# Projections, splits, first stack transfers and ternary signs of the keep-choice attention moved into the routed layer before it

## What was changed

`KeepFront` holds the parts, the stack of batch 0 and the signals of the work that is begun early; the routed layer 1 takes it as `guest`. At tile 36 PE projects q and k of batch 0 into the free up banks, ScalarE takes the high parts, VectorE the rests, GpSimd the mid and low parts. The stacks are split in a first group (two of eight head pairs, 16 KB for each transfer) and a second (six, 48 KB). The first group of batch 0 is issued in layer 1, by SyncE for q and by ScalarE for k; the second group at the start of layer 2, by SyncE alone. Later batches issue both groups, 48 transfers in all. The signs are made by VectorE in layer 1.

```diff
+GROUPS = (range(0, 2), range(2, KT))
+    def mid_part(self, pool, i):
+        pool.wait_ge(self["rest"].sem, self["rest"].at(0, i + 1))
+        pool.tensor_copy(self.parts[:, i, 1, :], self.rest[:, i, :]).then_inc(self["mid"].sem, 1)
+
+    def low_part(self, pool, i):
+        pool.wait_ge(self["mid"].sem, self["mid"].at(0, i + 1))
+        pool.tensor_tensor(self.parts[:, i, 2, :], self.rest[:, i, :], self.parts[:, i, 1, :], ALU.subtract)\
+            .then_inc(self["low"].sem, 1)
...
+    def load(self, queue, b, i, first, stack, halves=(0, 1)):
+
+        n = 2 * b + i
+        queue.wait_ge(self["ones_rows"].sem, self["ones_rows"].at(0, n + 1))
+        queue.wait_ge(self["low"].sem, self["low"].at(0, n + 1))
+        pairs = GROUPS[0 if first else 1]
+        for h in halves:
+            at = h * HALF + pairs.start * KHD
+            for r, part in enumerate((Q_PARTS, K_PARTS)[i]):
+                to = h * HALF + r * KHD
+                queue.dma_start(stack[to:to + KHD, i, pairs.start:pairs.stop, :],
+                                self.parts[at:at + len(pairs) * KHD, i, "hml".index(part), :])\
+                    .then_inc(self["loaded_first" if first else "loaded"].sem, 16)
...
 # routed layer, PE
+                    if guest and n == 15:
+                        guest.weight_total(pe, aux[:, 0:2])
+                    if guest and n == N:
+                        pe.wait_ge(L["product"].sem, L["product"].at(0, N - 1))
+                        pe.wait_ge(L["nx_xn"].sem, L["nx_xn"].at(0, 1))
+                        guest.project(pe, 0, psg[:, 0, :])
+                        guest.project(pe, 1, psu[:, 0, :])
...
 # routed layer, ScalarE
+                    if guest and n == N:
+                        guest.high_part(act, 0, psg[:, 0, :])
+                        guest.high_part(act, 1, psu[:, 0, :])
+                    if guest and n == N + 2:
+                        guest.load(act, 0, 1, True, guest.stack, (0,))
...
+                    if guest and n == N + 8:
+                        guest.load(act, 0, 1, True, guest.stack, (1,))
...
 # routed layer, VectorE
+                    if guest and n == 13:
+                        guest.weight_sums(dve)
+                    if guest and n == 17:
+                        guest.weight_scale(dve, aux[:, 0:2])
+                    if guest and n in (18, 20):
+                        guest.weight_signs(dve, (n - 18) // 2)
+                    if guest and n in (N, N + 1):
+                        guest.rest_part(dve, n - N, (psg, psu)[n - N][:, 0, :])
                     if normed(n, 3) is not None:
                         nx.keep(dve, normed(n, 3))
...
 # routed layer, GpSimd
                 for b in range(inner):
                     nx.rstd(pool, b)
+                    if guest and b == 0:
+                        for i in range(2):
+                            guest.mid_part(pool, i)
+                            guest.low_part(pool, i)
...
+                    if guest:
+                        guest.load(sync, 0, 0, True, guest.stack)
...
 # attention layer, ScalarE's high part of batch b
             if b:
+                act.wait_ge(L["loaded_first"].sem, L["loaded_first"].at(0, 16 * 24 * b))
                 act.wait_ge(L["loaded"].sem, L["loaded"].at(0, 16 * 24 * b))
...
 # attention layer, PE's first score step
-            if j == 0 and s == 0:
-                pe.wait_ge(L["loaded"].sem, L["loaded"].at(0, 16 * 24 * (b + 1)))
+            if j < 2 and s == 0:
+                loaded = L["loaded" if j else "loaded_first"]
+                pe.wait_ge(loaded.sem, loaded.at(0, 16 * 24 * (b + 1)))
...
 # attention layer, SyncE
-                for b in range(B):
+                begun.load(sync, 0, 0, False, stacks[0])
+                begun.load(sync, 0, 1, False, stacks[0])
+                for b in range(1, B):
                     for i in range(2):
-                        if b or i == 0:
-                            load_stacks(sync, b, i)
+                        begun.load(sync, b, i, True, stacks[b])
+                        begun.load(sync, b, i, False, stacks[b])
                 load_masks(sync)
```

More of the change, by code:

```diff
@@ L41, with __init__ @@
 class Layer:
-    def __init__(self, nc, name, core, groups, weights_later=False, **signals):
+    def __init__(self, nc, name, core, groups, weights_later=False, begun=None, **signals):
         self.nc, self.name, self.core = nc, name, core
@@ L51, in __init__ @@
             self.signals[key] = Signal(sem, per)
+        if begun:
+            self.sems += [signal.sem for signal in begun.signals.values()]
+            self.signals.update(begun.signals)
         for eng in (nc.tensor, nc.scalar, nc.vector, nc.gpsimd):
@@ L81, in __init__ @@
         self.x, self.xn, self.weights, self.landed, self.columns = x, xn, weights, landed, columns
-        self.spent = []
+        self.spent, self.front = [], None
     def clear_spent(self, nc):
@@ L610, with __init__, __getitem__, sb @@
 BEHIND = 14
-def routed_ffn(nc, core, name, group, E, routed, shared, gated, inner, last_in, load=None):
+KH, KHD = 16, 8
+KJ, KG = 4, 4
+KEPT, RECENT = 391, 64
+DROPPED = S - KEPT
+OLD = S - RECENT
+KT = KH // 2
+GROUPS = (range(0, 2), range(2, KT))
+HALF = P // 2
+Q_PARTS, K_PARTS = "hhmhlm", "hmhlhm"
+MASK_ROW = len(Q_PARTS) * KHD
+SHIFT_ROW = MASK_ROW + 1
+STEPS = ((3, (0,)), (3, (1,)), (2, (0,)), (2, (1,)), (1, (0, 1)), (0, (0, 1)))
+SPB = KJ * len(STEPS)
+LAG = 12
+class KeepFront:
+    SIGNALS = dict(ones_rows=2 * B, front=2 * B, high=2 * B, rest=2 * B, mid=2 * B, low=2 * B, loaded_first=16 * 24 * B,
+                   loaded=16 * 24 * B, rowsum=2, total=1, gamma=2, scaled=2, rounded=2, clipped=2)
+    SCALE = float(KHD) ** -0.5
+    def __init__(self, nc, core):
+        self.core, self.ctx = core, ExitStack()
+        self.signals = {key: Signal(nc.alloc_semaphore(f"keep_{key}"), per) for key, per in self.SIGNALS.items()}
+        self.parts, self.rest = self.sb(nc, "parts", [P, 2, 3, S], BF16), self.sb(nc, "rest", [P, 2, S])
+        self.stack = self.sb(nc, "stack", [P, 2, KT, S], BF16)
+        self.rowsum, self.gamma = self.sb(nc, "rowsum", [P, 2]), self.sb(nc, "gamma", [P, 2])
+        self.signs = [core.w("bitffn", "w1"), core.w("bitffn", "w2")]
+        self.magic = 1.5 * 2.0 ** 23
+    def __getitem__(self, key):
+        return self.signals[key]
+    def sb(self, nc, key, shape, dt=F32):
+        return self.ctx.enter_context(nc.sbuf_tensor(f"keep_{key}", shape, dt))
+    def project(self, pe, i, bank):
+        pe.matmul(bank, self.core.w("keep", ("wq", "wk")[i]), self.core.xn[:, 0:S], start=True, stop=True)\
+            .then_inc(self["front"].sem, 1)
+    def high_part(self, act, i, bank):
+        act.wait_ge(self["front"].sem, self["front"].at(0, i + 1))
+        act.activation(self.parts[:, i, 0, :], bank, ACT.Copy, scale=(-self.SCALE, 1.0)[i]).then_inc(self["high"].sem, 1)
+    def rest_part(self, dve, i, bank):
+        dve.wait_ge(self["high"].sem, self["high"].at(0, i + 1))
+        dve.scalar_tensor_tensor(out=self.rest[:, i, :], in0=bank, scalar=(-self.SCALE, 1.0)[i],
+                                 in1=self.parts[:, i, 0, :], op0=ALU.mult, op1=ALU.subtract).then_inc(self["rest"].sem, 1)
+    def mid_part(self, pool, i):
[5 more added lines that the diff above has]
+            .then_inc(self["low"].sem, 1)
+    def fill_ones(self, pool, i):
+        pool.tensor_copy(self.stack[:, i, :, :].bitcast(F32), self.core.w("const", ("q_ones", "k_ones")[i]).unsqueeze(2)
+                         .to_broadcast([P, KT, S // 2])).then_inc(self["ones_rows"].sem, 1)
+    def load(self, queue, b, i, first, stack, halves=(0, 1)):
[10 more added lines that the diff above has]
+                    .then_inc(self["loaded_first" if first else "loaded"].sem, 16)
+    def weight_sums(self, dve):
+        for i, m in enumerate(self.signs):
+            dve.tensor_reduce(self.rowsum[:, i:i + 1], m, AX.X, ALU.add, apply_absolute_value=True)\
+                .then_inc(self["rowsum"].sem, 1)
+    def weight_total(self, pe, bank):
+        pe.wait_ge(self["rowsum"].sem, self["rowsum"].at(0, 2))
+        pe.matmul(bank, self.core.w("norm", "ones"), self.rowsum[:, :], start=True, stop=True, skip_group_check=True)\
+            .then_inc(self["total"].sem, 1)
+    def weight_scale(self, dve, bank):
+        dve.wait_ge(self["total"].sem, self["total"].at(0, 1))
+        dve.tensor_scalar(self.gamma[:, :], bank, 1.0 / (DFF * D), 1e-5, ALU.mult, ALU.add).then_inc(self["gamma"].sem, 1)
+        dve.wait_ge(self["gamma"].sem, self["gamma"].at(0, 1))
+        dve.reciprocal(self.gamma[:, :], self.gamma[:, :]).then_inc(self["gamma"].sem, 1)
+    def weight_signs(self, dve, i):
+        m = self.signs[i]
+        dve.wait_ge(self["gamma"].sem, self["gamma"].at(0, 2))
+        dve.tensor_scalar(m, m, self.gamma[:, i:i + 1], None, ALU.mult).then_inc(self["scaled"].sem, 1)
+        dve.wait_ge(self["scaled"].sem, self["scaled"].at(0, i + 1))
```

(101 more changed lines are left out.)

## The computation

```python
x = x + _L0_attn_a_ref(_layernorm(x), ...)          # layer 0
x = x + _L0_ffn_ref(_layernorm(x), ...)             # layer 1, routed
x = x + _L0_attn_b_ref(_layernorm(x), ...)          # layer 2, keep-choice attention
...
def _L0_ffn_ref(x, Wr, Wg, Wu, Wd, Sg, Su, Sd):
    shared = jax.nn.silu(xf @ Sg) * (xf @ Su) @ Sd
    probs = jax.nn.softmax(xf @ Wr, axis=-1)
    topk_p, topk_i = jax.lax.top_k(probs, K)
    ...
        y = jax.nn.silu(xf @ wg) * (xf @ wu) @ wd
        return (acc + y * c[:, None], None)
...
# layer 2 forms q and k with x @ w_attn, scores all pairs causally, adds up how much weight
# each key gets, drops the least used old keys of each head, and attends to those kept
def _quantize(W):                                   # layers 5 and 7
    gamma = jnp.mean(jnp.abs(W))
    return jnp.clip(jnp.round(W / (gamma + EPS)), -1.0, 1.0)
```

## The kernel as it stood

| what | value |
|---|---|
| measured time | 2607.51 us |
| profiled execution: its own time, its span | 2612.94 us, 2611.2 us |
| PE busy | 2225.1 us (85%) |
| DVE busy | 1703.9 us (65%) |
| ACT busy | 1216.5 us (47%) |
| POOL busy | 699.1 us (27%) |
| 445 to 490 us (routed layer): PE busy | 44.90 of 45.00 us |
| 531 to 547 us (start of layer 2): PE busy | 0.19 of 16.00 us |
| 547 to 692 us (score steps): PE, DVE, ACT busy | 106.09, 123.01, 123.12 of 145.00 us |

### Its profile

The page is one execution under the profiler, slowest core; times in us unless marked ns, Lnnn a source line. Parts: engine busy times, 40 slices in busy tenths (PEclk is TensorE's granted clock), DMA queues, the critical chain, the costliest instruction groups (busy, mean ns, idle before and its releaser), DMA issues. The chain is left out here.

```text
span 2611.2 us, 30132 instructions
## 1 busy us (share of the span) xinstructions
PE 2225.1 (85%) x9848; PEld 923.0 (35%) x9888; DVE 1703.9 (65%) x2464; ACT 1216.5 (47%) x2420; POOL 699.1 (27%) x658
## 2 busy tenths in 40 slices
PE   8999999947469989787998779988878988878877
PEld 2333224312122224354454234433324436533332
DVE  5666665568877745653463664569995446569995
ACT  4655663258557853221342225346655422246653
POOL 1111110042211110121100010049981013149882
PEclk9999999979889989897866889999999999999989
DMA  3000000033000010000000000022220000012220
GB/s 162 1 1 1 1 1 1 1 49 50 1 2 1 1 59 38 1 1 1 0 1 1 1 0 1 0 74 98 87 69 1 0 1 2 1 62 94 93 78 17
DMA packets 24281, 68.64 MB, mean 26 GB/s; under 512 B 2816, under 2 KB 9024, under 8 KB 23360
## 3 DMA queue, kind: packets, MB, share of 16 engines
q1 hardware_dynamic: 23264, 65.94, 8.2%
q10 hardware_dynamic: 864, 0.79, 0.3%
HBM read 58.78 MB, written 1.57 MB: 23 GB/s over the span
## 5 line engine op out<-in xcount | busy, mean ns | idle before, releaser
L3816 POOL TENSOR_TENSOR l_drive<-l_du,l_bsb 128x1024 f32<-128x1024 f32 x126 | 296.4, 2374 | 41.4 <-DVE l_du L3717 26.3
L3568 DVE TENSOR_TENSOR_SCAN l_state<-l_decay,l_drive 128x1024 f32<-128x1024 f32 x128 | 289.9, 2278 | 10.0 <-ACT l_decay L3509 9.3
L3398 PE MATMUL l_py<-l_state,w_const 128*128 128x512 f32 x512 | 256.9, 628 | 41.5 <-DVE l_state L3576 29.8
L241 POOL TENSOR_TENSOR l_nx_small<-l_nx_small,w_norm 128x4 f32<-128x4 f32 x50 | 53.4, 1068 | 866.4 <-DVE l_nx_small L234 866.4
L403 ACT ACTIVATE l_probs<-l_psp,l_stats 128x512 f32<-128x512 f32 x256 | 173.1, 683 | 147.1 <-DVE l_stats L413 147.1
L3509 ACT ACTIVATE l_decay<-l_delta,l_a 128x511 f32<-128x511 f32 x256 | 164.9, 680 | 119.8 <-DVE l_state L3568 119.6
L1324 DVE TENSOR_REDUCE l_tops<-l_ring 128x2 f32<-128x1024 f32 x128 | 151.5, 1220 | 45.6 <-PE l_ring L1315 45.2
L411 DVE TENSOR_REDUCE l_stats<-l_psp 128x2 f32<-128x1024 f32 x128 | 156.1, 1219 | 29.3 <-PE l_psp L363 28.9
L760 DVE SCALAR_TENSOR_TENSOR l_product<-l_psu,w_gated,l_first 128x512 f32<-128x512 f32 x104 | 78.0, 750 | 131.8 <-ACT l_first L734 131.5
L1396 ACT ACTIVATE l_shared<-l_ring 128x512 f32<-128x512 f32 x256 | 139.0, 598 | 46.1 <-PE l_ring L1386 45.9
L3398 PEld LDWEIGHTS l_py<-l_state,w_const 128*128 128x128 f32 x512 | 100.3, 200 | 153.8 <-issue 87.1
(11 more groups left out here) (623 smaller groups left out, 4242.5 us busy)
## 6 DMA issues: line engine op xcount, KB each, us to landing
l_bsb<-l_rows SPq DMA_DIRECT2D x64, 512.0 KB, 3.7
l_csb<-l_rows SPq DMA_DIRECT2D x32, 256.0 KB, 3.1
l_stack<-l_parts SPq DMA_DIRECT2D x84, 64.0 KB
w_gated<-in_gated SPq DMA_DIRECT2D x1, 3297.5 KB, 10.3
w_mha<-in_mha SPq DMA_DIRECT2D x1, 2568.5 KB, 11.4
w_ssm<-in_ssm SPq DMA_DIRECT2D x2, 1171.0 KB, 14.3
w_moe<-in_moe SPq DMA_DIRECT2D x1, 2248.0 KB, 18.3
w_const<-in_const SPq DMA_DIRECT2D x1, 1131.0 KB, 13.6
```

The costliest lines, as they stand in the source:

```text
L3398: mm = pe.matmul(py[:, t, :], eye, state[:, k % STATES, t, :], start=False, stop=k % NS == NS - 1, skip_group_check=True)
L3568: dve.tensor_tensor_scan(state[:, k % STATES, :, :].rearrange("p t s -> p (t s)"), decay[:, k % 2, :, :].rearrange("p t s -> p (t s)"), dr ...
L3816: pool.tensor_tensor(drive[:, k % RING, :, :], du[:, :, :], bsb[:, k // 2 % RING, k % 2, :].unsqueeze(1).to_broadcast([P, CT, S]), ALU.mult)\
```

## A guess before measuring

A chain of latency and transfers, not an engine, was taken to bound the kernel at the layer boundary. A gain of 12.5 us minus about 3 given back led to 2598 us, range 2590 to 2610.

## Measured

The kernel needs nearly the same time, 0.22% less.

The change takes 2603.48 us (median of 14 runs, 2598.15 to 2607.97) against 2608.78 us before (14 runs, 2603.94 to 2615.31): the ratio is 0.9978, 95% interval 0.9968 to 0.9988, so 5.3 us or 0.2% faster. The profiled execution took 2607.97 us with a span of 2605.8 us.

What follows compares the result with a forecast made beforehand.

Steps and rivals of the forecast that it cites:

- what bounded the boundary: Between the routed layer's last update (515.27) and first score matmul (546.81): latency and transfers bind, no engine; 17.07 us waiting for stacks.
- the price in the routed layer: Routed layer ends 4 us later: four projection matmuls, 2.2 us, and the second batch's inverse root behind four GpSimd passes.
- the high part of batch 1: ScalarE's high part for the second batch, at 553.23 before, comes 12 to 13 us earlier, after transfers landing near 540.5.
- what later batches give back: Later batches issue 48 transfers instead of 24: high parts 38.5 us apart against 37.46, 1 us on each of two intervals.
- The rival that did not come: Small transfers hold the queue 0.92 us like 64 KB ones: intervals grow 14 us, about 2625 us; chance of slower 0.15.

## Afterwards

### Why the prediction was right in direction and too large in size

The forecast was 2598 us, a gain of 9.5, in a range of 2590 to 2610; the time is 2603.5, a gain of 5.3 (ratio 0.9978, 0.9968 to 0.9988). The chances named were 0.55 for faster, 0.30 for within 0.3% and 0.15 for slower; a gain of 0.2% is the middle case, not the one held likeliest.

**Main cause.** The transfers that delayed the first scores moved out of the gap between the layers, which brought ScalarE's next high part forward by 13.64 us in the profiled execution, from 553.23 to 539.59. The same change splits the stacks of every later batch into 48 transfers instead of 24, and that takes about 5.5 us back. With the early start kept and the later batches' 24 transfers put back, the kernel took 2597.9 us instead of 2603.5. With the split alone, put into the old kernel, it took 2614.6 us against 2609.2 (1.0025, 1.0012 to 1.0038). The traces show where the time goes: with the change 11.58 us of the 13.64 were lost again before the choice of keys began, at 696.07; with the later batches' 24 transfers put back 2.98 of 14.22 were, and the choice began at 686.89. So not all of the 11.58 us is the split's, and these two executions overstate it: the one traced of the change lies 4.5 us above its median, the other 4.9 below.

**Right: what bounded the boundary.** The forecast said that a chain of transfers, and no engine, set the 31.5 us between the routed layer's last update and the first scores. The first scores went from 546.81 to 522.10, and three score steps ran before the stop.

**Right: the price in the routed layer.** It was put at 4 us, for four projection matmuls and for an inverse root behind four GpSimd passes. The last update moved from 515.27 to 519.55, 4.28 us. The root moved from 498.38 to 502.69 behind passes of 0.61, 1.16, 0.61 and 1.16 us.

**Right: the high part of batch 1.** It was expected 12 to 13 us earlier and came 13.64 earlier, at 539.59 instead of the 540.5 worked out. In part that is luck. The forecast gave batch 0's remaining transfers 17 to 18 us by the rate of 64 KB transfers, 66 to 71 GB/s. What took the time were their 24 issues, from 520.57 to 537.56, 0.71 us each; in batch 1 the issues of 16 KB and of 48 KB followed each other equally fast, so the bytes did not set the pace.

**Wrong: what later batches give back.** This term was put at 1 us on each of two intervals. Four things were wrong in it:
- A batch's 48 issues were priced at 0.65 us each, read from whole transfers, 31 us in all. They took 34.54 us, 0.72 each, though the transfers were smaller.
- The interval was taken as issue time plus fixed steps, 38.5 us. In the profiled execution that form held and its sizes did not: 4.16 us up to the first issue, 34.54 for the issues and 2.02 from there to the next high part make 40.72, and in the second interval 4.12, 35.09 and 2.02 make 41.23; before it was 37.46 and 37.45. The form is not the whole, though. With the later batches' 24 transfers put back the first interval was still 40.44, and of the ten intervals in the five profiled executions with the split six ended without a stop of ScalarE for a transfer.
- The clock was left out. Behind the stop of 3.66 us at 621.54 TensorE was granted 0.50 over 625 to 630, the level of 1.2 GHz, and 0.78 over 620 to 640, where the kernel before had 1.00; the second projection's high part came 8.95 us after the first instead of 7.18.
- The stretch from batch 3's high part to the choice was not in the sum. It grew from 69.99 to 74.53.

The Trainium skill, page "DMA: Bandwidth & Descriptors", section "Issuing engines are not separate DMA queues", calls the sequencer's time to initiate a DMA usually small relative to the DMA itself. Here it was not small against the time that a transfer takes of the queue: an issue of a split stack's transfer took 0.66 us, while 64 KB at the 71 GB/s read before the change take 0.92 us and 16 KB would take 0.23 (estimates from that row).

**The rival that did not come.** A small transfer holding the queue as long as a 64 KB one would have stretched the intervals by 14 us; they grew by 3.3 and 3.8. Its premise held in part: a small transfer did take as long to issue as a large one, but 0.72 us and not 0.92.

**Settled and open.** That the split of the later batches costs time is shown twice, by taking it away (5.6 us between the medians) and by adding it alone (5.5 us). How the cost divides between waiting and clock is open. For the waiting speaks that a second buffer for the parts, with which ScalarE stopped for no transfer, brought the kernel to 2599.3 us; TensorE's first scores then waited 2.1 and 1.9 us for the transfers instead, and the choice began at 690.35. For the clock speak two runs. With extra matmuls during the first stop, which did not hold the clock behind it, the intervals were 40.92 and 40.81 although neither ended in a stop of ScalarE for a transfer, and the granted clock was 0.79 over 540 to 580 and 0.83 over 580 to 620. With all stacks whole for every batch, batch 0 too, an interval of 41.73 appeared without any such stop, at 0.80.

The size of the gain is open too. In two profiled executions of the change the choice began 2.06 and 1.88 us earlier than in the one before, less than the 5.3 us of the medians. From there to the end no instruction's work was changed, yet that part of the program took between 1902.4 and 1913.1 us in the eight profiled executions; whether the remaining 3 us are an effect of the change or chance, no run here tells.

### What to carry to other kernels

Splitting a transfer so that its first part lands early is worth it only where someone waits for that part: here only batch 0 could gain by it, and the three batches that copied the scheme paid for it. Even batch 0's gain is not shown: with its stacks whole as well, all issued early, the kernel took 2599.95 us (0.9950 to 0.9978 of the time before), with batch 0 alone split 2597.9 (0.9947 to 0.9981). Before doubling a number of transfers, compare issues times their measured spacing with the period in which the buffer must come free: 34.5 us against 37.5 left 3, and the steps ahead of the first issue and behind the last took 6.2. When a start is brought forward, follow the next gate too: here the waits behind it and the lower clock returned 11.58 us of 13.64 in one execution. And a trace is one execution: set its differences beside those of the medians before calling them the price.

### What the runs showed of the hardware

- Transfers of 48 KB kept the DMA engines busy for a share of 0.25 at 72 GB/s, transfers of 64 KB for 0.57 at 71 GB/s: the same rate at less than half the busy share. Here the share could not be read as a measure of the rate.
- On SyncE a transfer of a split stack (16 or 48 KB) took 0.66 us to issue in the median, a whole one (64 KB) 0.61: smaller did not issue faster.
- With all stacks whole, VectorE's subtraction of two SBUF tiles, 0.69 us otherwise, took 3.49 us beside a GpSimd copy that began 0.85 us earlier and took 3.78 us; a reduction from PSUM started during that copy took its usual 0.67 us. The cast ahead of them, beside the end of another GpSimd copy, a memset and the start of this one, took 1.39 instead of 0.43 us. With the second buffer for the parts the same 3.49 and 1.39 us came again, beside a copy of 3.79 us. The Trainium skill, page "SBUF — State Buffer", section "Who interferes with whom", says that a VectorE instruction with two SBUF inputs and a GpSimd instruction that reads SBUF shut each other out. The trace agrees for the side that came second: the subtraction ended 0.56 us after the copy, near the 0.69 us that it takes alone.
- With extra matmuls during ScalarE's first stop for transfers the granted clock was 1.00 over 10 us in which TensorE had 4.16 and 3.15 us of work in each 5 us, 0.78 over the next 5 us, with 0.94 us of work, and 0.54 over the 5 us after that, with 4.19 us.
